# Score products in bursts of three half tiles, with row products two heads ahead

**Profiler page.** The page is one execution under the profiler, slowest core; times in us unless marked ns, Lnnn a source line. Parts: engine busy times, 40 slices in busy tenths (PEclk is TensorE's granted clock), DMA queues, the critical chain, the costliest instruction groups (busy, mean ns, idle before and its releaser), DMA issues. The chain is left out here.

```text
span 2668.5 us, 61574 instructions
## 1 busy us (share of the span) xinstructions
PE 2436.2 (91%) x19409; PEld 1493.3 (56%) x19411; DVE 1897.6 (71%) x2969; ACT 1622.3 (61%) x3310; POOL 638.3 (24%) x890
## 2 busy tenths in 40 slices
PE   7999999999999999999999988848699999998675
PEld 4344344344443443443443337737599999998665
DVE  5688788889888888887889947864334443444676
ACT  3577687778787787786778865512244444443333
POOL 1012111212213203212111015437700000001776
PEclk7699799999999999998999989969999999999787
DMA  4354454545545545544445428736522222223554
GB/s 98 69 101 81 86 95 82 109 81 98 99 78 95 98 79 98 99 76 86 80 83 100 85 78 265 226 104 208 184 72 71 72 73 70 72 71 93 154 164 136
DMA packets 209372, 277.98 MB, mean 104 GB/s; under 512 B 45752, under 2 KB 174104, under 8 KB 209184
## 3 DMA queue, kind: packets, MB, share of 16 engines
q1 hardware_dynamic: 196896, 241.94, 40.6%
q0 software_dynamic: 12288, 33.57, 3.9%
HBM read 91.79 MB, written 81.79 MB: 65 GB/s over the span
## 5 line engine op out<-in xcount | busy, mean ns | idle before, releaser
L417 DVE TENSOR_REDUCE rmax<-ps_rows 128x1 f32<-128x1024 f32 x1024 | 1246.1, 1224 | 197.7 <-PE ps_rows L485 175.8
L383 ACT ACTIVATE probs<-ps_cols 128x512 f32<-128x512 f32 x2048 | 1113.1, 597 | 229.1 <-PE ps_cols L499 160.0
L499 PE MATMUL ps_cols<-q_r,k_r 50*128 50x512 f32 x2048 | 778.1, 460 | 16.8 <-issue 16.6
L485 PE MATMUL ps_rows<-k_r,q_r 48*128 48x512 f32 x2048 | 778.8, 462 | 3.9 <-DVE rmax L417 3.6
L510 PE MATMUL ps_o<-probs,v_st 128*32 128x256 f32 x8192 | 677.6, 404 | 0.0
L499 PEld LDWEIGHTS ps_cols<-q_r,k_r 50*128 50x128 f32 x2048 | 315.4, 191 | 438.0 <-ACT probs L383 316.8
L510 PEld LDWEIGHTS ps_o<-probs,v_st 128*32 128x32 f32 x8192 | 164.1, 110 | 394.2 <-ACT probs L383 247.0
L485 PEld LDWEIGHTS ps_rows<-k_r,q_r 48*128 48x128 f32 x2048 | 315.5, 193 | 19.3 <-DVE rmax L417 17.7
L297 POOL TENSOR_TENSOR mparts<-rmax,zeros 128x8 fp32r<-128x8 f32 x128 | 26.1, 204 | 1233.2 <-DVE rmax L417 1233.2
L1013 POOL DMA_INDIRECT ff_y_in<-rows_out,ff_to x128 | 126.6, 989 | 559.9 <-DVE ff_wsl L1276 517.9
L1292 DVE TENSOR_TENSOR ff_hT_lo<-ff_ps_h,ff_hT_hi 128x384 fp32r<-128x384 f32 x200 | 111.2, 556 | 176.0 <-ACT ff_hT_hi L1094 175.8
(11 more groups left out here) (189 smaller groups left out, 3322.6 us busy)
## 6 DMA issues: line engine op xcount, KB each, us to landing
q_r<-parts SPq DMA_DIRECT2D x768, 64.0 KB, 2.4
k_r<-parts SPq DMA_DIRECT2D x768, 64.0 KB, 2.5
rows_in<-zeros SPq DMA_DIRECT2D x136, 128.0 KB, 2.3
ff_u_in<-rows_in SPq DMA_DIRECT2D x136, 128.0 KB, 2.0
rows_out<-ff_sums SPq DMA_DIRECT2D x136, 128.0 KB, 1.9
ctx_d<-ctx_sb SPq DMA_DIRECT2D x8, 1024.0 KB, 4.7
ff_c_in<-ctx_d SPq DMA_DIRECT2D x64, 128.0 KB, 2.8
ff_x_in<-in_x SPq DMA_DIRECT2D x64, 128.0 KB, 2.8
```

The costliest lines, as they stand in the source:

```text
L383: nc.scalar.activation(probs[:, g % PROBS, j * MM_N:(j + 1) * MM_N], ps_cols[i % BANKS][:, :], ACT.Exp, scale=SCALE).then_inc(exp_done, 1)
L417: nc.vector.tensor_reduce(rmax[:, n % 2, qt:qt + 1], ps_rows[i % 2][:, :], AX.X, ALU.max).then_inc(rows_free, 1)
L485: mm = pe.matmul(ps_rows[i % 2][:, j * MM_N:(j + 1) * MM_N], q_r[HIGH_ROWS:HIGH_ROWS + KS, n % RING, qt * P:(qt + 1) * P], k_r[HIGH_ROWS:H ...
L499: pe.matmul(ps_cols[i % BANKS][:, :], k_r[0:KM, n % RING, kt * P:(kt + 1) * P], q_r[0:KM, n % RING, j * MM_N:(j + 1) * MM_N], start=True, ...
```

**Starting point.**

| what | before |
|---|---|
| median of three timed executions | 2670.79 us (2654.21 to 2672.34) |
| the profiled execution, its own time | 2670.5 us |
| its span in the profile | 2668.5 us |
| TensorE (PE) busy | 2436.2 us, 91% |
| VectorE (DVE) busy | 1897.6 us, 71% |
| ScalarE (ACT) busy | 1622.3 us, 61% |
| GpSimd (POOL) busy | 638.3 us, 24% |

**Reference program.**

```python
qkv = x @ qkv_w.T + qkv_b
q, k, v = jnp.split(qkv, 3, axis=-1)          # each to (B, NH, S, HD)
scores = jnp.einsum('bhqd,bhkd->bhqk', q, k) / np.sqrt(HEAD_DIM)
attn = jax.nn.softmax(scores, axis=-1)
context = jnp.einsum('bhqk,bhkd->bhqd', attn, v)
...
x = _layernorm(x + _L0_attn_ref(x, ...))
x = _layernorm(x + _L0_ffn_ref(x, ...))
```

**Patch.** The unit of TensorE's loop is no longer a tile (two halves of 512) but a burst of three halves, the number of `ps_cols` banks. Each half of a burst is a cols product and the rows product of 32 halves (two heads) later. Behind a burst come the values of all tiles whose halves all precede the burst: one or two tiles. The misc turn follows a burst, and ScalarE and VectorE follow the same order. ScalarE's copy of `ps_o` comes behind the exponentials of the first burst that begins in a new head. The loads of a head are split: the upper partitions (for rows) and the lower ones (for cols) have semaphores of their own, the upper are freed by `rows_done` and loaded a head earlier, and the loads of the maxima move from SyncE to GpSimd.

```diff
+    HALVES = HEADS * NT * NHALF
+    PER_HEAD = NT * NHALF
+    AHEAD = 2 * PER_HEAD
+    def misc_after(i):
+        n = max(i + BANKS - 6, 0) // PER_HEAD
+        return n if n < HEADS and i < PER_HEAD * n + 6 <= i + BANKS else None
...
         @block.tensor
-            for g in range(last):
-                n, kt = g // NT, g % NT
-                for j in range(NHALF):
-                    if g + 1 < last:
-                        cols(2 * (g + 1) + j)
-                    if n + 2 < HEADS:
-                        rows(n + 2, kt, j)
-                if g:
-                    values(g - 1)
-                if kt == 2:
-                    misc(next(order))
+            done = 0
+            for i in range(0, HALVES, BANKS):
+                for c in range(i, min(i + BANKS, HALVES)):
+                    cols(c)
+                    if c + AHEAD < HALVES:
+                        rows(c + AHEAD)
+                while NHALF * (done + 1) <= i:
+                    values(done)
+                    done += 1
+                if misc_after(i) is not None:
+                    misc(miscs[misc_after(i) + 1])
...
         @block.scalar
-                    if kt == 1 and n:
-                        evac_o(n - 1)
-                    if kt == 3 and chunk_of(n):
-                        evac_chunk(n)
+            for i in range(0, HALVES, BANKS):
+                for c in range(i, min(i + BANKS, HALVES)):
...
+                n = i // PER_HEAD
+                if n and i - BANKS < PER_HEAD * n:
+                    evac_o(n - 1)
+                n = misc_after(i)
+                if n is not None and chunk_of(n):
+                    evac_chunk(n)
...
         @block.sync
-                if n >= RING:
-                    sp.wait_ge(cols_done, 16 * (n - RING + 1))
...
+            def load_high(n):
+                if n >= RING:
+                    sp.wait_ge(rows_done, NT * (n - RING + 1))
+                load(n, HIGH_ROWS, high_in)
+            def load_low(n):
+                if n >= RING:
+                    sp.wait_ge(cols_done, PER_HEAD * (n - RING + 1))
+                load(n, 0, low_in)
...
                 if n + 3 < HEADS:
-                    load(n + 3)
+                    load_low(n + 3)
+                if n + 4 < HEADS:
+                    load_high(n + 4)
...
         @block.gpsimd
+            def load_max(n):
+                pool.wait_ge(m_ev, n + 1)
+                for r in range(2):
+                    pool.dma_start(q_r[KS + r:KS + r + 1, n % RING, :].bitcast(F32),
+                                   m_rows[NT * r:NT * (r + 1), n % 2, :].bitcast(F32)
+                                   ).then_inc(m_in[n % 2], 16)
```

More of the change, by code:

```diff
@@ L68, in chunk_no @@
         return N_FIRST + N_CHUNKS * (n // NH) + chunk_of(n)[3]
[L72 to L75, removed]
-            turns.append(("misc", 0, None, None))
-    for n in range(HEADS):
-        for kt in range(NT):
-            if n + 2 < HEADS:
-                turns.append(("rows", n + 2, kt))
-            if kt == 2:
-                turns.append(("misc", n + 1 if n + 1 < HEADS else None, n - 1 if n else None,
-                              n if chunk_of(n) else None))
+    HALVES = HEADS * NT * NHALF
[4 more added lines that the diff above has]
+        return n if n < HEADS and i < PER_HEAD * n + 6 <= i + BANKS else None
+    turns = []
+    for t in range(2 * NT):
+        turns.append(("rows", t))
+        if t == NT + 2:
+            turns.append(("misc", 0, None, None))
+    for i in range(0, HALVES, BANKS):
+        for c in range(i, i + BANKS):
+            if c % NHALF == 0 and c + AHEAD < HALVES:
+                turns.append(("rows", (c + AHEAD) // NHALF))
+        n = misc_after(i)
+        if n is not None:
+            turns.append(("misc", n + 1 if n + 1 < HEADS else None, n - 1 if n else None,
+                          n if chunk_of(n) else None))
     turns.append(("misc", None, HEADS - 1, None))
     place = {t: i for i, t in enumerate(turns)}
+    miscs = [i for i, t in enumerate(turns) if t[0] == "misc"]
     with ExitStack() as ctx:
@@ L149, in attention @@
         parts_done = sem("parts_done")
-        aug_in = [sem(f"aug_in{i}") for i in range(RING)]
+        low_in = [sem(f"low_in{i}") for i in range(RING)]
+        high_in = [sem(f"high_in{i}") for i in range(RING)]
         rows_done = sem("rows_done")
@@ L166, in attention @@
         blanked = sem("blanked")
-        LOADS = 16 * 12
+        LOADS = 16 * 6
         def loaded(n):
@@ L191, in _, with load @@
                 sp.dma_start(k_r[KS:KM, r, :].bitcast(F32), minus[:, :]).then_inc(minus_in, 16)
-            def load(n):
+            def load(n, base, landed):
                 b, h = n // NH, n % NH
@@ L200, in load @@
                     sp.wait_ge(parts_done, 8 * (b - 1) + 4 * hf + 4)
-                if n >= RING:
-                    sp.wait_ge(cols_done, 16 * (n - RING + 1))
                 for side, ring in enumerate((q_r, k_r)):
                     for j, part in enumerate(PLACES[side]):
[L206 to L220, removed]
+                        sp.dma_start(ring[base + 16 * j:base + 16 * j + 16, n % RING, :].bitcast(F32),
+                                     parts[r:r + 16, 2 * hf + side, part, :].bitcast(F32)
+                                     ).then_inc(landed[n % RING], 16)
+            def load_high(n):
[6 more added lines that the diff above has]
+                load(n, 0, low_in)
+            for n in range(2):
+                load_high(n)
+            for n in range(2):
+                load_low(n)
+                load_high(n + 2)
+            load_low(2)
             blanks = blank.shape[0] // P
@@ L224, in _ @@
                 if n + 3 < HEADS:
-                    load(n + 3)
+                    load_low(n + 3)
+                if n + 4 < HEADS:
+                    load_high(n + 4)
                 for j in range(n, blanks, HEADS):
                     sp.dma_start(blank[j * P:(j + 1) * P, :], zeros[:, :]).then_inc(blanked, 16)
-                if n + 1 < HEADS:
-                    load_max(n + 1)
                 if h == 5 and b + 2 < B:
@@ L275, in split_tile @@
                 for m in range(last - RING + 1, last + 1):
-                    pool.wait_ge(aug_in[m % RING], loaded(m))
+                    pool.wait_ge(low_in[m % RING], loaded(m))
+                    pool.wait_ge(high_in[m % RING], loaded(m))
                 nc.gpsimd.tensor_tensor(parts[:, o, HI, :], qk_sb[:, o % 2, :], none, ALU.add
@@ L307, in _ @@
             split_max(0)
+            load_max(0)
             for n in range(HEADS):
@@ L311, in _ @@
                     split_max(n + 1)
+                    load_max(n + 1)
                 if n + 2 < HEADS:
@@ L373, in _ @@
                 first_qk(p)
-            for n in range(HEADS):
-                for kt in range(NT):
-                    g = n * NT + kt
-                    for j in range(NHALF):
[L379 to L384, removed]
-                    if kt == 1 and n:
-                        evac_o(n - 1)
-                    if kt == 3 and chunk_of(n):
-                        evac_chunk(n)
+            for i in range(0, HALVES, BANKS):
+                for c in range(i, min(i + BANKS, HALVES)):
+                    g, j = c // NHALF, c % NHALF
+                    act.wait_ge(cols_done, c + 1)
+                    if j == 0 and g >= PROBS:
+                        act.wait_ge(pv_done, g - PROBS + 1)
+                    nc.scalar.activation(probs[:, g % PROBS, j * MM_N:(j + 1) * MM_N], ps_cols[c % BANKS][:, :],
+                                         ACT.Exp, scale=SCALE).then_inc(exp_done, 1)
+                n = i // PER_HEAD
+                if n and i - BANKS < PER_HEAD * n:
+                    evac_o(n - 1)
+                n = misc_after(i)
+                if n is not None and chunk_of(n):
+                    evac_chunk(n)
             evac_o(HEADS - 1)
@@ L411, in _, with row_max @@
                                                ).then_inc(lo_done, 1)
-            def row_max(i, n, qt):
+            def row_max(t):
+                n, qt = t // NT, t % NT
                 if qt == 0 and n >= 2:
                     dve.wait_ge(m_split, 2 * (n - 1))
-                dve.wait_ge(rows_done, n * NT + qt + 1)
-                nc.vector.tensor_reduce(rmax[:, n % 2, qt:qt + 1], ps_rows[i % 2][:, :], AX.X,
+                dve.wait_ge(rows_done, t + 1)
+                nc.vector.tensor_reduce(rmax[:, n % 2, qt:qt + 1], ps_rows[place[("rows", t)] % 2][:, :], AX.X,
                                         ALU.max).then_inc(rows_free, 1)
@@ L437, in norm, with turned @@
                                         ALU.mult).then_inc(norm_done, 1)
[L439 to L446, removed]
+            def turned(i):
+                if turns[i][1] is not None:
+                    evac_m(i, turns[i][1])
+                if turns[i][2] is not None:
+                    norm(i, turns[i][2])
```

(54 more changed lines are left out.)

**Estimate beforehand.** TensorE and VectorE were taken as nearly equal in pace, VectorE the limit between misc turns; about 57 us of misc-turn wait less a 15 us stall gave a 42 us gain, to 2,628 us, 8 times in 10 between 2,565 and 2,685.

**After the run.** Run time went up by 11.5%.

| what | before | after |
|---|---|---|
| median of timed executions | 2663.93 us (2654.21 to 2672.34) | 2964.19 us (2954.80 to 2986.80) |
| ratio, 95% interval | 1 | 1.1155 [1.108, 1.123] |
| the profiled execution, its own time | 2670.5 us | 2961.66 us |
| its span in the profile | 2668.5 us | 2959.9 us |
| PE / DVE / ACT / POOL busy, us | 2436.2 / 1897.6 / 1622.3 / 638.3 | 2582.1 / 1864.3 / 1596.1 / 778.1 |

A forecast was written before the change was run, and what follows sets the result against it.

The forecast's parts named there:

- VectorE would become the limit: Attention, between misc turns: VectorE needs 3.69 us for three tiles, TensorE 3.50 to 3.61, so little is gained there.
- TensorE would reach the misc turn 0.3 to 0.6 us of each head ahead: Misc turn: that much of VectorE's 1.25 us wait goes, 38 to 77 us in 128 heads, about 57.
- a saving of 0.37 us and not of 0.11 to 0.22: TensorE, three tiles: fewer changes between score and value products, at 0.11 us each, were to save 0.11 to 0.22 us.
- Seven maxima in 8.62 us: VectorE between two misc turns, kernel before: 1.23 us per maximum, set beside TensorE's 1.24 us per tile.
- The copy of `ps_o`: New head's first values, one head in three: stall up to 1.2 us, two thirds hidden, about 15 us lost.
- the split loads, and the loads of the maxima from GpSimd: Loads of the attention's heads and maxima: taken as free, with no term in the sum.
- The strongest way to the other side: Attention: stall not hidden, VectorE and ScalarE wait by turns, 0.5 us more per head, about 2,735 us; slower had 0.14.

**Why the prediction was wrong.**

The change was forecast to gain 42 us, to 2,628 us; the kernel took 2964.19 us, 11.5% more than before.

**The main cause.** The new order tears tiles of row scores apart, and VectorE waits for their second halves. A burst has three halves, and a tile of row scores has two. Every second burst therefore opens a `ps_rows` tile that only the next burst completes. Its first half waits for VectorE to empty one of the two `ps_rows` tiles, and its second half stands behind the values of two tiles, 1.44 us later. VectorE has one maximum to take in that time, and then waits 0.92 us in three tiles, which take 4.40 us and not 3.72. With the row products put back to whole tiles, and cols, values and loads as changed, three tiles took 3.71 us and the kernel 2701.63 us: 262.56 us back. The granted clock from 800 to 1200 us rose from 0.94 to 1.00 with it, which is an estimated 40 us of that. With the order of the values alone turned round, so that the second half stands behind the values of one tile and comes 1.00 us later, VectorE's wait fell from 0.92 to 0.48 us and the kernel took 2814.37 us.

The Trainium skill, "Perfetto Trace Analysis", section Identifying Performance Opportunities (Optimization Strategy), says that a gap which repeats on the engine that should be saturated can mean that there isn't enough SBUF or PSUM for the next tile. The trace agrees that VectorE's wait repeats, and that TensorE in turn waits for a PSUM tile; but with whole tiles VectorE's waits fell from 3.95 to 2.12 us per head with no more PSUM. So the order in which the two tiles are filled made about half of them; whether more tiles would have done it too was not tried.

**The step that failed.** The forecast said that between misc turns VectorE would become the limit, and that TensorE would reach the misc turn 0.3 to 0.6 us of each head ahead. It added up each engine's work for three tiles and took the larger sum, with no term for the waits of one engine on the other. That holds only if the buffers between the two let both run; with two `ps_rows` tiles and a torn one neither did. TensorE's own work did shrink, by more than forecast: the two bursts take 0.89 us each and the values 0.57 and 1.00 us where nothing is waited for, 3.35 us for three tiles against 3.72, a saving of 0.37 us and not of 0.11 to 0.22. All of it, and 0.68 us more, went into waits. With whole tiles three tiles still took 3.71 us and not 3.35.

**VectorE's pace was misread too.** Seven maxima in 8.62 us of the kernel before were taken as VectorE's own 1.23 us each. That was TensorE's pace, 1.24 us for a tile: in the kernel after, three maxima with rows at hand take 3.49 us, 1.16 each. An engine whose records stand close together may still be led by another.

**The copy of `ps_o`.** The first values of a new head must wait until ScalarE has copied `ps_o`. The forecast named this wait and charged it 15 us, two thirds of it hidden behind VectorE's maxima. With the first values of a new head held back by one group the kernel took 75 us less, and on top of whole tiles 54 us less (2647.55 us). It was hardly hidden, since VectorE had no rows in store: where TensorE's values waited 0.50 us for the copy, VectorE then stood 1.63 us without a maximum.

**The loads.** The forecast took the split loads, and the loads of the maxima from GpSimd, as free. Alone, on the old order, they gained 1.2% (2617.21 us, a ratio of 0.9878). So the new order of products cost more than the result shows: 1.1155 less 0.9878, 12.8 points of the time before. In ratios to the kernel before, whole tiles bring 1.1155 to 1.0184, so torn tiles are 9.7 points of it; the first values held back as well bring 1.0184 to 0.9955, so the late copy behind them is 2.3. The 0.8 left are most likely the burst's own, since a head of that last kernel takes 11.81 us and not the 11.43 of the old order with the new loads; their cause stays open.

**What was right.** The strongest way to the other side was put as bursts that leave VectorE and ScalarE waiting by turns. The kind was right and its size was not: 0.5 us per head was named, and from 800 to 1200 us a head took 14.35 us after and 11.72 before, 2.63 more. The range, to 2,685 us, left no room for it.

**What to carry to other kernels.**

When the unit of a loop changes, lay it beside the unit of every buffer that it fills: a burst of three halves suits three banks of 512, but tears every third tile of a two-deep buffer of 1024, and the half that is left open holds a buffer idle through whatever stands between. Before the work of two engines is summed and the larger taken, walk one period of the new order through the buffers between them, with the waits. A change of order that comes with a change of loads is worth timing in two parts: here the loads gained 1.2% that the order hid.

**What the runs showed of the hardware.**

TensorE's clock fell behind a stretch of waits, though not behind each. Windows of the kernel after (start and end, length, busy us and instructions of PE, PEld, DVE, ACT and POOL, then the granted clock, DMA share and GB/s):

```profile
1012.00:1014.30 2.30, 1.48 (x15) 0.43 (x12) 1.80 (x2) 1.71 (x4) 0.10 (x1) 1.00 0.65 107
1014.30:1016.00 1.70, 1.70 (x12) 0.98 (x14) 0.14 (x1) 0.17 (x1) 0.00 (x0) 0.60 0.64 106
...
1020.00:1028.00 8.00, 8.00 (x54) 3.15 (x52) 4.52 (x4) 3.98 (x8) 1.10 (x4) 0.50 0.07 12
...
1100.00:1104.00 4.00, 3.17 (x28) 1.39 (x27) 2.37 (x3) 2.31 (x6) 0.35 (x2) 1.00 0.61 101
```

From 1012 us TensorE was busy 1.48 of 2.30 us, with waits for VectorE and for the copy of `ps_o`, and the clock then fell from 1.00 (2.4 GHz) to 0.50 (1.2 GHz) until about 1028 us. The Trainium skill, "TensorE: Matmul & The Clock Gate", Part 1: The HAM clock gate, names these two levels; the windows agree in that the lower is half of the higher. From 1100 to 1104 us, with the same two waits, the clock stayed at 1.00, so the waits alone don't settle it. Where the clock falls, a wait costs more than its length: three heads at full clock (1065.62 to 1107.74 us) took 14.04 us each, against 14.35 on average from 800 to 1200 us at a mean of 0.94, which is an estimated 40 us in 128 heads.

Values of two tiles in one group took 1.00 us to the next product (1008.74 to 1009.74 in the kernel after), and those of one tile 0.57 (1006.23 to 1006.80), so a second tile behind the first costs 0.43 us. A burst of three halves without a wait took 0.89 us (1005.34 to 1006.23), where two halves had taken 0.67 before (1005.99 to 1006.66). In three tiles the joined values save 3 x 0.57 - 1.57 = 0.14 us and the joined score products 3 x 0.67 - 2 x 0.89 = 0.23, together the 0.37 us that the bursts would bring if nothing waited.
